# Scales of both FFN weights from the maxima of their factors, the second weight split by halves, eighteen idle matmuls at the head, and new orders

## The diff under test

The scale of w1 is no longer taken from the largest entry of the product but from a bound: 512 times the largest entry of Wq times the largest of the routers. That of w2 is bounded in the same way from Wout, the leaf values and the bias. The maxima are taken over the factors as they arrive, so the w1 scale can be made before the product is done; the hi and lo parts have fewer spare bits (TOP less 9 or less). The two halves of w2 are scaled and split straight from PSUM, each by itself, with the sign folded into the scale. Eighteen idle matmuls instead of eight run first. In TensorE's order the second half of w2 follows the first logits and peak2 comes earlier; the order of the loads is new (half of Wout first, x later), and so are the orders of all engines throughout the kernel.

```diff
-    WARM_UP = 8
+    WARM_UP = 18
-    ORDER = [("busy", WARM_UP), ("w1", 0), ("w1", 1), ("w2", 0, 0), ("w2", 0, 1), ("peak1", 0), ("w2", 0, 2),
-             ("rows0", 0), ("rows0", 1), ("scale1", 0), ("w2", 0, 3), ("w2", 1, 0), ("w2", 1, 1), ("w2", 1, 2),
-             ("w2", 1, 3), ("tile0", 0), ("peak2", 0), ("tile0", 1), ("scale2", 0), ("leaves1", 0, 0),
-             ("leaves1", 0, 1), ("ffn1", 0, 0), ("peaks", 0), ("ffn1", 0, 1), ("scales", 0), ("rows1", 1, 0),
+    ORDER = [("busy", WARM_UP), ("w1", 0), ("w1", 1), ("peak1", 0), ("w2", 0, 0), ("w2", 0, 1), ("w2", 0, 2),
+             ("scale1", 0), ("rows0", 0), ("rows0", 1), ("w2", 0, 3), ("peak2", 0), ("tile0", 0), ("tile0", 1),
+             ("scale2", 0), ("w2", 1, 0), ("w2", 1, 1), ("w2", 1, 2), ("w2", 1, 3), ("leaves1", 0, 0),
+             ("leaves1", 0, 1), ("ffn1", 0, 0), ("ffn1", 0, 1), ("peaks", 0), ("rows1", 1, 0), ("rows1", 1, 1),
...
@@ the loads, on SyncE's queue
+            load_wout(0)
             load_routers()
             load_wq(0)
+            load_leaves()
+            load_wq(1)
             load(0)
-            load_wq(1)
-            load_leaves()
-            load_wout(0)
             load_wout(1)
             load(1)
+            load(2)
             load_wx()
+            load(3)
             load_wa()
-            load(2)
+            move_squares(2, 1)
             load(4)
-            load(3)
-            move_squares(2, 1)
...
@@ ScalarE
-            def sign_w2():
-                act.wait_ge(w2_product, 2)
-                act.wait_ge(sign_read, 2)
-                nc.scalar.activation(w2_s[:, 1, :], psum[:, W2_BANKS[1], :], ACT.Copy, scale=sign[:, :])\
-                  .then_inc(w2_signed, 1)
-            def w2_hi():
-                act.wait_ge(w2_signed, 1)
-                weights_hi(W2_READY, [(w2h[:, :, :], w2_s, W_2)])
+            def w2_hi(j):
+                act.wait_ge(w2_scaled, KL)
+                act.wait_ge(w2_product, j + 1)
+                nc.scalar.activation(w2h[:, j, :], psum[:, W2_BANKS[j], :], ACT.Copy, scale=w2_scales[:, j:j + 1])\
+                  .then_inc(w2_hi_made, 1)
+            w1_hi()
             first_rows_hi(0)
             first_rows_hi(1)
-            w1_hi()
-            sign_w2()
             tanh_1(0, 0)
-            w2_hi()
+            wx_peak()
+            w2_hi(0)
+            w2_hi(1)
             leaves1_hi(0, 0)
             leaves1_hi(0, 1)
-            wx_peak()
             wa_peak()
-            gate_weights_hi(0)
             for t in range(4):
                 rows_hi(1, 1, t)
+            for t in range(3):
+                gate_weights_hi(t)
...
@@ VectorE
+            def bound(ready, cols, halves, other):
+                first = halves[0]
+                row_peaks(ready, factor_row[:, first:first + 3], 3)
+                link(nc.vector.scalar_tensor_tensor(peak_row[:, cols], factor_row[:, first:first + 1],
+                                                    factor_row[:, first + 1:first + 2],
+                                                    factor_row[:, other:other + 1], ALU.max, ALU.mult))
...
-            def w1_peak():
-                dve.wait_ge(w1_product, 1)
-                nc.vector.reduce_max(peak[:, W1_COL], psum[:, W1_BANKS, 0:NODES], AX.XY,
-                                     apply_absolute_value=True).then_inc(peaked, 1)
+            def factor_peak(col, w, semaphore):
+                nc.vector.reduce_max(factors[:, col:col + 1], w, AX.XY, apply_absolute_value=True)\
+                  .then_inc(semaphore, 1)
+            def routers_peak():
+                dve.wait_ge(loaded_routers, 16)
+                factor_peak(ROUTERS_FACTOR, routers_t[:, :, :], w1_factors)
+            def wq_peak(h):
+                dve.wait_ge(loaded_wq[h], 16)
+                factor_peak(WQ_FACTORS[h], wq_s[:, 2 * h:2 * h + 2, :], w1_factors)
...
             def w1_scale():
-                set_scale(W1_READY, W1_COL)
+                bound(W1_READY, W1_COL, WQ_FACTORS, ROUTERS_FACTOR)
+                set_scale(W1_READY, W1_COL, D.bit_length() - 1)
             def w2_scale():
-                set_scale(W2_READY, W2_COL)
+                bound(W2_READY, W2_COL, WOUT_FACTORS, LEAVES_FACTOR)
+                dve.wait_ge(bias_peaked, 1)
+                link(nc.vector.tensor_scalar(peak_row[:, W2_COL], peak_row[:, W2_COL], float(D), bias_peak[:, :],
+                                             ALU.mult, ALU.add))
+                set_scale(W2_READY, W2_COL, 1)
+                dve.wait_ge(scale_known, W2_READY)
+                dve.wait_ge(sign_read, 2)
+                for j, of in enumerate((sign_twice, sign)):
+                    nc.vector.tensor_tensor(w2_scales[:, j:j + 1], of[:, :], scales[:, 0, W2_COL], ALU.mult)\
+                      .then_inc(w2_scaled, 1)
...
-            def combine_w2(j):
-                if j == 0:
-                    dve.wait_ge(w2_product, 1)
-                    link(nc.vector.tensor_scalar(w2_s[:, 0, :], psum[:, W2_BANKS[0], :], sign_twice[:, :], None,
-                                                 ALU.mult))
-                else:
-                    dve.wait_ge(w2_signed, 1)
-                ins = nc.vector.reduce_max(peak_w2[:, j:j + 1], w2_s[:, j, :], AX.X, apply_absolute_value=True)
-                if j:
-                    link(ins)
-                    nc.vector.tensor_tensor(peak[:, W2_COL], peak_w2[:, 0:1], peak_w2[:, 1:2], ALU.max)\
-                      .then_inc(peaked, 1)
+            def w2_lo(j):
+                dve.wait_ge(w2_hi_made, j + 1)
+                nc.vector.scalar_tensor_tensor(w2l[:, j, :], psum[:, W2_BANKS[j], :], w2_scales[:, j:j + 1],
+                                               w2h[:, j, :], ALU.mult, ALU.subtract).then_inc(w2_lo_made, 1)
...
             halve_biases()
+            decay_bias()
+            routers_peak()
+            b_peak()
+            wq_peak(0)
+            wout_peak(0)
+            leaves_peak()
+            wq_peak(1)
             row_stats(1, 0, 0)
             row_stats(1, 0, 1)
             row_moments(1, 0)
-            w1_peak()
-            decay_bias()
+            wout_peak(1)
             w1_scale()
+            for t in range(3):
+                row_stats(1, 1, t)
             first_rows_lo(0)
             first_rows_lo(1)
-            row_stats(1, 1, 0)
             w1_lo()
-            row_stats(1, 1, 1)
-            row_stats(1, 1, 2)
-            combine_w2(0)
-            combine_w2(1)
+            w2_scale()
             row_stats(1, 1, 3)
-            w2_scale()
             tree_1(0)
-            w2_lo()
             row_moments(1, 1)
+            w2_lo(0)
+            w2_lo(1)
             leaves1_lo(0, 0)
```

More of the change, by code:

```diff
@@ L151, in macaron_kernel @@
         unread = sb("unread", [P, KD])
+        factors, factor_row = sb("factors", [P, 6]), sb("factor_row", [1, 6])
+        bias_peak = sb("bias_peak", [1, 1])
+        w2_scales = sb("w2_scales", [P, KL])
         sign_row, one = sb("sign_row", [1, P]), sb("one", [1, 1])
-        sign, sign_twice, peak_w2 = sb("sign", [P, 1]), sb("sign_twice", [P, 1]), sb("peak_w2", [P, KL])
+        sign, sign_twice = sb("sign", [P, 1]), sb("sign_twice", [P, 1])
         peak = sb("peak", [P, 4])
@@ L424, in _ @@
             row_scales(1, 3)
-            for t in range(1, 4):
+            for t in range(4):
                 normalise_row(1, 2, t)
@@ L432, in _ @@
                 columns_lo(2, 1, t)
+            for t in range(4):
+                columns_lo(1, 3, t)
             row_scales(2, 2)
-            columns_lo(1, 3, 0)
-            columns_lo(1, 3, 1)
             row_shift(2, 2)
-            columns_lo(1, 3, 2)
-            columns_lo(1, 3, 3)
+            row_scales(3, 0)
+            row_shift(3, 0)
             row_scales(1, 4)
-            row_scales(3, 0)
             normalise_row(1, 4, 0)
             normalise_row(1, 4, 1)
-            row_shift(3, 0)
-            for t in range(4):
+            for t in range(3):
                 columns_lo(2, 2, t)
@@ L452, in _ @@
             row_scales(3, 1)
-            columns_lo(2, 3, 0)
             row_shift(3, 1)
-            for t in range(1, 4):
+            for t in range(4):
                 columns_lo(2, 3, t)
-            columns_lo(3, 1, 0)
-            columns_lo(3, 1, 1)
             row_scales(2, 4)
-            columns_lo(3, 1, 2)
+            for t in range(3):
+                columns_lo(3, 1, t)
+            row_shift(2, 4)
             columns_lo(3, 1, 3)
-            row_shift(2, 4)
             row_scales(3, 2)
@@ L692, in _ @@
-            r_square(0, 3)
             columns_hi(2, 1, 0)
             columns_hi(2, 1, 1)
-            for t in range(4):
-                r_rest(0, t)
+            r_rest(0, 1)
+            r_decay(0, 2)
             columns_hi(2, 1, 2)
             columns_hi(2, 1, 3)
+            r_decay(0, 3)
+            r_square(0, 2)
+            r_square(0, 3)
+            r_rest(0, 2)
+            r_rest(0, 3)
```

(308 more changed lines are left out.)

171 lines of the change are left out of this document (91 added, 80 removed), and 32 rows, old and new, of the table ORDER.

## What the kernel has to compute

```python
x = x + 0.5 * ffn(layernorm(x))      # Wq, routers, leaf_values, Wout_w, Wout_b
x = x + rglru(layernorm(x))          # Wa, Wx, ba, bx, Lam
x = x + 0.5 * ffn(layernorm(x))

def ffn(x):
    q = einsum('btd,ed->bte', x, Wq)
    gate = sigmoid(q @ routers.T)                 # 255 nodes of a tree of depth 8
    leaf_prob = product of gate or 1 - gate on the path to each of 256 leaves
    ret = leaf_prob @ leaf_values                 # leaf_keys is unused
    return einsum('btd,ed->bte', ret, Wout_w) + Wout_b

def rglru(x):
    r, i = sigmoid(x @ Wa.T + ba), sigmoid(x @ Wx.T + bx)
    at = sigmoid(Lam) * exp(-r * log(8))
    bt = sqrt(1 - at * at) * (i * x)
    y[t] = at[t] * y[t-1] + bt[t]                 # along the sequence
```

## The kernel as it stood

| | |
|---|---|
| median of 3 runs | 245.12 us (244.41, 245.12, 264.41) |
| profiled execution, own time | 244.89 us |
| its span on the slowest core | 243.1 us (8 cores: 238.8 to 243.1) |
| mean granted TensorE clock, core 3 | 0.979 |
| TensorE busy | 221.1 us (91%) |
| VectorE busy | 188.8 us (78%) |
| ScalarE busy | 168.2 us (69%) |
| GpSimd busy | 89.0 us (37%) |

### Profiler output for the unedited kernel

How to read it: one execution, slowest core, us unless ns; L and a number is a source line. 1 busy time by engine, 2 the same in 40 slices (tenths; PEclk the granted TensorE clock), 3 DMA queues, 4 the chain that set the end, 5 groups by cost and what they waited for, 6 DMA issues and landing times. The chain is left out here.

```text
span 243.1 us, 3918 instructions; the slowest of 8 cores (238.8 to 243.1 us)
## 1 busy us (share of the span) xinstructions
PE 221.1 (91%) x1334; PEld 140.1 (58%) x1334; DVE 188.8 (78%) x477; ACT 168.2 (69%) x275; POOL 89.0 (37%) x127
## 2 busy tenths in 40 slices
PE   5399947999999999999999999999998989896993
PEld 5386432579488444665446574446847678475740
DVE  3024979899898987379769997998498999983683
ACT  2501237498457895797896989979998899865510
POOL 1061006483825073940850214407404084072400
PEclk9999995799999999999999999999999999999999
DMA  5999970000001643007303042150034620040036
GB/s 113 214 306 330 323 269 3 0 0 3 1 0 19 157 69 108 0 3 177 81 0 88 4 88 85 21 154 0 0 89 74 186 87 3 0 162 13 0 118 230
DMA packets 10821, 21.75 MB, mean 89 GB/s; under 512 B 1073, under 2 KB 2609, under 8 KB 10546
## 3 DMA queue, kind: packets, MB, share of 16 engines
q1 hardware_dynamic: 10656, 21.50, 32.2%
q10 hardware_dynamic: 146, 0.01, 0.0%
HBM read 9.44 MB, written 4.19 MB: 56 GB/s over the span
## 5 line engine op out<-in xcount | busy, mean ns | idle before, releaser
L886 DVE BATCH_NORM_STATS2 stats<-resid 128x6 f32<-128x512 f32 x48 | 31.1, 682 | 4.6 <-DMA resid<-in_x 4.3
L567 ACT ACTIVATE norm<-resid,shift,rstd 128x512 f32<-128x512 f32 x32 | 27.7, 933 | 6.0 <-POOL shift L376 5.8
L403 POOL TENSOR_TENSOR n2l<-cols,n2h 128x512 f16<-128x512 f32 (+1 forms) x20 | 19.8, 1015 | 30.2 <-ACT n2h L575 29.4
L1429 PE MATMUL psum<-n2h,wxh 128*128 128x512 f16 (+1 forms) x80 | 25.8, 336 | 0.0
L1429 PE MATMUL psum<-n2h,wxl 128*128 128x512 f16 (+1 forms) x80 | 25.8, 336 | 0.0
L1429 PE MATMUL psum<-n2h,wal 128*128 128x512 f16 (+1 forms) x80 | 25.4, 336 | 0.0
L1429 PE MATMUL psum<-n2h,wah 128*128 128x512 f16 (+1 forms) x80 | 25.4, 336 | 0.0
L366 POOL TENSOR_SCALAR var_eps<-moments 128x4 f32<-128x4 f32 (+1 forms) x15 | 3.0, 198 | 57.0 <-DVE moments L891 56.8
L403 POOL TENSOR_TENSOR n3l<-norm,n3h 128x512 f16<-128x512 f32 (+1 forms) x12 | 12.5, 1066 | 20.8 <-ACT n3h L575 20.8
L1435 PE MATMUL psum<-n2l,wxh 128*128 128x512 f16 (+1 forms) x80 | 19.0, 337 | 0.0
L1435 PE MATMUL psum<-n2l,wah 128*128 128x512 f16 (+1 forms) x80 | 18.8, 336 | 0.0
(11 more groups left out here) (149 smaller groups left out, 566.4 us busy)
## 6 DMA issues: line engine op xcount, KB each, us to landing
out_x<-resid SPq DMA_DIRECT2D x7, 512.0 KB, 3.4
resid<-in_x SPq DMA_DIRECT2D x3, 1024.0 KB, 19.8
cols<-squares_b SPq DMA_DIRECT2D x12, 256.0 KB, 4.4
norm<-squares SPq DMA_DIRECT2D x12, 256.0 KB, 4.4
norm<-in_w_q SPq DMA_DIRECT2D x2, 512.0 KB, 10.6
resid<-in_x SPq DMA_DIRECT2D x2, 512.0 KB, 16.2
norm<-in_w_out SPq DMA_DIRECT2D x2, 512.0 KB, 11.3
state<-in_w_x SPq DMA_DIRECT2D x1, 1024.0 KB, 17.1
```

The lines of the kernel that those rows point to most:

```text
L403: nc.gpsimd.tensor_tensor(split_view(nl[n][:, k, :], g), by_token(columns_of(n, g), g, k), split_view(nh[n][:, k, :], g), ALU.subtract).th ...
L567: nc.scalar.activation(to, of, ACT.Identity, bias=shift[n][:, at:at + 1], scale=rstd[n][:, at:at + 1]).then_inc(normed[n], 1)
L886: nc.vector.bn_stats(stats[n][:, at, :], resid[:, at, :]).then_inc(stat[n], 1)
L1429: nc.tensor.matmul(o, *pairs_[q], start=(q == 0), stop=False)
```

## Expected

TensorE, busy 91% of the span, was taken as the bound. Head terms of 1 + 2.5 + 3 = 6.5 us were cut to 4.3 us because VectorE paces part, giving 240.8 us, range 237.8 to 244.2.

## Measured

New time over old: 0.9645, so faster.

The changed kernel is faster: its fast runs against those of before give a ratio of 0.9645, with a 95% interval of 0.9527 to 0.9763. In some executions of any of these kernels the cores of one or both dies get a lower clock; such runs (258.36 and 259.17 us of the four here, all of one experiment and all but one of another) are left out of every comparison, and of a profile taken in one only cores 4 to 7, at full clock in each, are read. The other two took 236.67 and 236.84 us, against 244.41 to 246.87 us before. The profiled execution took 236.84 us (before 244.89), its slowest core had a span of 235.0 us (before 243.1).

The account below looks back on a forecast made before the run.

Parts of the forecast that it names:

- behind 60 us the same work stays on a saturated TensorE and should change little: After the head, where TensorE is busy almost without a break from 60 to 180 us: little change, no gain counted.
- the clock's term of 3 us: Ten microseconds after the tree gap, granted clock 0.58 and 0.50: at full clock TensorE's work takes about half, gaining 3 us.
- the 2.2 us that I took off the whole sum for VectorE: In the low-clock windows VectorE, busy 4.86 and 4.78 of 5 us, paces the work: 4.3 us left of 6.5.
- Cold w1 products: Kernel start: eighteen idle matmuls reach to Wq's arrival, worth up to 2 us; Wq queued behind half of Wout takes back about 1.
- The maximum over the product: Head, w1 scale: this 1.22 us maximum leaves the path; six maxima of the factors fall in VectorE's idle time before 20 us.
- The second half of w2 behind the first logits: Head: these 3.70 us of products, moved behind the logits, fill TensorE's 2.94 us wait for the tree, gaining about 2.5 us.

## Review

### Why the prediction was too small

I forecast 240.8 us, a gain of 4.3 us, all of it in the head (the first 60 us, up to the second group's FFN 1). The kernel took 236.7 us, and the span of the slowest core fell by 8.1 us.

**The main cause is the new order behind the head, which I had put at nothing.** The step that failed is "behind 60 us the same work stays on a saturated TensorE and should change little". With the head of before and only the order behind it new the kernel had a ratio of 0.9804 (0.9757 to 0.985) to the one before, 4.8 us. A saturated TensorE only hid how far behind it the other engines were. Before, VectorE stood 5.0 us at once waiting for the transposes of the recurrence's first result; between the second group's first FFN 1 addition and the fourth group's first scan it was idle for 20.2 us, and with the new order for 11.9. TensorE gained next to nothing from that for 115 us behind that addition (681 records started before, 685 with the new order). Only behind some 180 us, where it waits for scans and row scaling, was VectorE's lead turned into time: TensorE's idle time behind the addition fell from 5.0 to 2.2 us. The rest of the gain stands in TensorE's busy time and was not followed further. The full gain takes both parts of the order: with the new order only between 60 and 180 us the kernel gained 2.5 us (ratio 0.9899, 0.9858 to 0.994), the fourth group's scans came 6 us earlier, and a wait of 2.0 us for the last group's rows stayed; with the new order only behind 180 us it gained nothing that can be measured (0.9968, 0.9929 to 1.0007), as that wait was only traded for one of 2.0 us for the scans. Which call of the lists does most of it in the middle was not isolated.

**The head: right in direction, 3.4 us where I had 4.3, but by terms that missed both ways.** By that much the second group's first FFN 1 addition moved (median over the cores, 62.3 to 58.9 us; kernels with the same old head differ by up to 0.9 us in it). That the sum came near is in part luck: the clock's term of 3 us was nearly worthless, and the 2.2 us that I took off the whole sum for VectorE hid most of that. Its terms came out thus.

- Cold w1 products, forecast at 2 us for eighteen idle matmuls less 1 us for the later load of Wq. The idle matmuls were worth 1.5 us: with eight in place of eighteen the changed kernel took 237.87 and 238.90 us instead of 236.67 and 236.84, and the second group's first FFN 1 addition came 1.5 us later. The products take 7.1 us on most cores instead of 7.4 to 9.6, but they begin 1.1 us later (10.5 and 9.4 us, medians), so they end 0.2 us earlier: of 1 us net that is left.
- The maximum over the product was to leave the path. Another took its place: VectorE's list has the maximum over the second half of Wout (1.22 us, on the slowest core behind a wait of 1.13 us for its load) right ahead of the w1 scale. From the end of the w1 products to the scale it took 3.9 us before and 3.9 us after (medians). With eight idle matmuls the w1 products end later, that maximum no longer holds the scale up on seven of the eight cores, and it takes 3.3 us there: the bound itself is worth 0.6 us and not 1.2.
- The second half of w2 behind the first logits, forecast at 2.5 us for the gap in which TensorE waited for the tree. The gap is closed (2.94 us became 0.51 us), but most of the gain lies elsewhere: from the w1 scale to the first logits the kernel takes 3.5 us instead of 5.5, with the 3.7 us of products out of the way, and from the logits to that addition 33.7 us instead of 34.8. These 3 us also hold what the head's new order and the clock give; no run tells them apart.
- The clock at half speed, forecast at 3 us: the one term that was wrong by itself. In the kernel of before, twelve idle matmuls in the gap held the granted clock at 1.00 on two of the eight cores. There they cut TensorE's time in the next ten microseconds by 2.4 us (core 0), and yet from the first logits to that FFN 1 addition it took 34.63 us instead of 34.69, and 34.62 instead of 34.71 on the other core. The gate weights were scaled at 42.90 us against 42.91, and TensorE waited longer instead. On the other six cores the clock fell a little later all the same, so the equal times of the two kernels (0.9995, 0.9942 to 1.0048) do not show what the clock is worth there. What it is worth together with the new scales was not timed.

On the clock the Trainium skill ("TensorE: Matmul & The Clock Gate", HAM oscillation — how this bites in real kernels) reckons the penalty in wall time as the throttled time multiplied by one less the clock ratio. By that rule, an estimate, some ten microseconds at half clock would cost 5 us. The trace agrees that a wait comes before the lower clock (2.94 us, then 0.56 and 0.76 on core 0), and not with the price: on the two cores where the clock was held it was 0.1 us, as other engines paced the stretch.

### What to carry to other kernels

A stretch in which the bounding engine is 100% busy is not neutral ground: compare there how much work the other engines get done. Here what VectorE had gained in it was turned into time only later, where TensorE waits for the others. A wait that is removed at the end only pays if the chain behind the next wait has been brought forward too: here the end alone gave nothing, the middle alone 2.5 us, and both 4.8 us. A scale that is made earlier is only worth what stands between it and its inputs: with one more maximum on the same engine ahead of it, it came 3.9 us behind the products, as before. And a low clock costs only what the row after it waits for: look first whether the waits would simply grow, and read the clock of every core before taking an experiment as a test of it.

### What the runs showed of the hardware

The granted clock of the windows does not show TensorE's cold start. Before, ten w1 records took 4.07 us in one window and 24 took 5.00 us in the next, at a clock column of 1.00 in both. The idle matmuls show the same step: sixteen records take 3.78 us in the kernel of before, and thirty-six take 5.92 us in the changed one, so that the last twenty took 2.14 us, 0.107 us each against 0.236. The two lines, before and after:

```profile
3.42 3.78 PE L1370 MATMUL psum<-ident 128*128 128x128 f32 x16
```

```profile
3.42 5.92 PE L1405 MATMUL psum<-ident 128*128 128x128 f32 x36
```

The Trainium skill warns of this ("TensorE: Matmul & The Clock Gate", Seeing it yourself): the recorded clock events have been seen to be unreliable. These lines agree, so at the start of a kernel the mean time of a record is the better reading.

The w1 products can start only when Wq is there, and the new order of the loads costs something: they began between 8.4 and 11.5 us on the eight cores before (median 9.4), and between 10.0 and 11.7 us (median 10.5) with half of Wout ahead of Wq.

A filled gap does not hold the granted clock by itself. With twelve idle matmuls in the gap of 2.94 us it stayed at 1.00 on two cores; on the other six it was between 0.50 and 0.73 from 40 to 45 us, on core 2 after a later wait of 2.2 us.
